# Sums of terms on TensorE: float32 transposes that accumulate in PSUM, for float32 products with the identity

**Profiler page.** One profiled execution on the slowest core, in us unless ns is written; L12 is line 12 of the kernel. 1 busy time (PEld: TensorE's weight loads), 2 busy tenths in 40 slices (PEclk: granted clock), 3 DMA queues, 4 the chain that ended last, 5 costly groups with the idle time before them and its releaser, 6 DMA issues. The chain is left out here.

```text
span 1533.2 us, 30342 instructions
## 1 busy us (share of the span) xinstructions
PE 1358.5 (89%) x8412; PEld 946.7 (62%) x8413; DVE 974.4 (64%) x2140; ACT 495.4 (32%) x956; POOL 490.3 (32%) x533
## 2 busy tenths in 40 slices
PE   2778999999999952898999896999999999997897
PEld 1567788888888842455555553666666666664454
DVE  2677888888888845566776664444444444442688
ACT  1112222222222111244344342444444444443232
POOL 1455656566666620333333331000000000001563
PEclk9899999999999975899999998999999999999999
DMA  4234464646454422465555662222222222222897
GB/s 133 81 108 129 125 179 130 182 128 179 134 177 131 142 88 108 173 196 189 191 191 198 200 200 88 76 82 84 87 83 84 86 82 82 82 82 81 309 335 254
DMA packets 105569, 217.27 MB, mean 142 GB/s; under 512 B 13152, under 2 KB 13152, under 8 KB 105536
## 3 DMA queue, kind: packets, MB, share of 16 engines
q1 hardware_dynamic: 89376, 161.68, 34.0%
q0 software_dynamic: 16160, 55.19, 10.6%
HBM read 122.37 MB, written 94.45 MB: 141 GB/s over the span
## 5 line engine op out<-in xcount | busy, mean ns | idle before, releaser
L575 PE MATMUL a_ps_y<-a_kv,a_toep 128*128 128x288 f32 x1280 | 338.7, 422 | 40.1 <-DVE a_prods L765 37.6
L575 PEld LDWEIGHTS a_ps_y<-a_kv,a_toep 128*128 128x128 f32 x1280 | 247.2, 197 | 109.0 <-issue 37.6
L986 PE MATMUL e_ps_gu<-gu_hi,e_xT 128*128 x1152 | 282.4, 314 | 0.0
L965 POOL DMA_INDIRECT l_g<-y_sorted,slots x64 | 64.3, 1005 | 523.4 <-POOLq L794 484.9
L510 POOL TENSOR_TENSOR a_halves<-a_prods 128x512 f32<-128x512 f32 x128 | 175.4, 1380 | 142.3 <-DVE a_prods L765 142.1
L986 PE MATMUL s_ps_gu<-shared_gu_hi,s_xT 128*128 128x352 f16 x768 | 191.0, 318 | 11.0 <-DMA s_xT<-xT_rows 11.0
L986 PE MATMUL e_ps_gu<-gu_lo,e_xT 128*128 x576 | 180.7, 314 | 0.0
L1093 DVE SCALAR_TENSOR_TENSOR e_hid<-e_ps_gu,scales,e_gated 128x352 f32<-128x352 f32 x72 | 42.0, 584 | 172.3 <-PE e_ps_gu L986 172.3
L986 PEld LDWEIGHTS e_ps_gu<-gu_hi,e_xT 128*128 128x128 f16 x1152 | 113.1, 98 | 52.9 <-issue 0.4
L1022 PE MATMUL e_ps_y<-down_hi,e_hT 128*128 (+1 forms) x432 | 140.3, 379 | 1.0 <-ACT e_hT L1061 1.0
L986 PE MATMUL s_ps_gu<-shared_gu_lo,s_xT 128*128 128x352 f16 x384 | 122.1, 318 | 0.0
(11 more groups left out here) (174 smaller groups left out, 2286.5 us busy)
## 6 DMA issues: line engine op xcount, KB each, us to landing
x_sorted<-a_zero SPq DMA_DIRECT2D x72, 256.0 KB, 4.9
e_x<-x_sorted SPq DMA_DIRECT2D x72, 256.0 KB, 2.6
y_sorted<-e_y SPq DMA_DIRECT2D x72, 256.0 KB, 2.0
a_c_in<-in_ctx SPq DMA_DIRECT2D x32, 256.0 KB, 5.9
a_x_in<-in_x SPq DMA_DIRECT2D x32, 256.0 KB, 5.7
a_toep<-kpad SPq DMA_DIRECT2D x32, 256.0 KB, 5.9
a_x_again<-in_x SPq DMA_DIRECT2D x32, 256.0 KB, 3.5
x_rows<-a_x SPq DMA_DIRECT2D x32, 256.0 KB, 3.1
```

The lines of the kernel that those rows point to most:

```text
L575: mm = pe.matmul(out, toep[:, u, t], kv[:, u, r, :].rearrange("p b n -> p (b n)"), start=(ib == 0), stop=(ib == lb))
L965: pool.indirect_dma_start(out=g[:, m % SL, k, :], out_offset=None, in_=y_dram[:, :], in_offset=bass.IndirectOffsetOnAxis(ap=slots[:, k, t: ...
L986: mm = pe.matmul(out, xT[:, x_slot(w), a, kb, :], b[:, bass.ds(e, 1), kb, k * F:(k + 1) * F].rearrange("p a f -> p (a f)"), start=(kb == 0 ...
```

**Starting point.**

| | before |
|---|---|
| time, median of 3 runs | 1534.68 us (1531.59 to 1534.95) |
| profiled execution, its time | 1534.91 us |
| its span | 1533.2 us |
| TensorE busy (PE) | 1358.5 us, 89% |
| weight loads (PEld, beside PE) | 946.7 us, 62% |
| VectorE busy (DVE) | 974.4 us, 64% |
| ScalarE busy (ACT) | 495.4 us, 32% |
| GpSimd busy (POOL) | 490.3 us, 32% |
| sums of terms (L589, 896 records) | 105.4 us busy, mean 275 ns |
| convolutions (L575, 1280 records) | 338.7 us busy, mean 422 ns |

**Reference program.**

```python
kv = jnp.einsum('bhil,bhjl->bijhl', k_, v_)
y = irfft(rfft(kv, n=2 * L) * rfft(ssm_kernel, n=2 * L), n=2 * L)[..., :L]   # causal convolution along l
out = y + kv * D[None, None, None, :, None]
out = jnp.einsum('bijhl,bhil->bjhl', out, q_)                                  # sum over i
x = x + out
```

**Patch.** The sums of terms are issued in transpose mode. The stationary operand (a term), the moving operand (the identity), the accumulation flags and the order stay.

```diff
                     for k in range(terms):
                         mm = pe.matmul(ps_sum[:, lb * P:(lb + 1) * P], halves[:, u, lb, k, :], ident[:, :],
-                                       start=(k == 0), stop=(k == terms - 1))
+                                       start=(k == 0), stop=(k == terms - 1), is_transpose=True)
                 mm.then_inc(summed, 1)
```

**Effect.** Run time went up by 0.64%.

| | before | after |
|---|---|---|
| time, median of 3 runs | 1534.68 us | 1543.13 us (1541.88 to 1544.75) |
| ratio to before, 95% interval | | 1.0064 [1.0048, 1.0079] |
| profiled execution, its time | 1534.91 us | 1543.13 us |
| its span | 1533.2 us | 1541.4 us |
| TensorE busy | 1358.5 us | 1327.8 us |

The change makes the kernel slower: the medians lie 8.45 us apart, and the ratio of the runs is 1.0064. In the profiled executions 7.1 us of the 8.2 us between the spans are there when the router's count starts, so they arise in the attention. TensorE has 30.7 us less work in the records, but its convolutions, which weren't touched, take 12.7 us more, and it idles 41.6 us more ahead of them.

A forecast was written before the change was run, and what follows sets the result against it. TensorE was taken to bound the attention, a VectorE loop almost as long: of 1.7 us per head leaving TensorE, 0.25 us gained over some 26 heads, 6.5 us in all, giving 1528 us, range 1518 to 1536.

The forecast's parts named there:

- the gaps are short, so I give it little: Attention: TensorE's idle gaps after the change were called too short for the clock to fall much; slower got 0.09.
- way to slower: Attention: gaps and transposes bring the clock to 0.86, 13.4 us of work per head becomes 15.5, kernel 1548 us; slower 0.09.
- wait for other things and gain nothing: First heads of the attention, TensorE busy 48.08 of 60 us: they wait for other things, so no gain.
- a gain of 0.25 us per steady head, 6.5 us in all: Attention: of about 1.7 us per head leaving TensorE, 0.25 us reaches the period, over some 26 heads 6.5 us.
- The loop through VectorE: Attention, per head: weighing 7.48 us, slack 0.39, convolution start to next weighing 7.17; 14.65 us, 14.8 with semaphore and weight load.
- The price of the sums: Attention, sums of terms: 28 records in 3.29 us per head become fourteen transposes of 0.11 us each, 1.5 us.
- 59.52 of 60 us busy: Attention before the change: TensorE looks like the bound, at granted clock 1.00, a head every 15.04 us.
- The idle time of 1.2 us: Attention, ahead of the third block: TensorE will idle near 1.2 us per head after the change.

**Why the prediction was wrong.**

Forecast were 1528 us, at most 1536; measured were 1543.13 us, a ratio of 1.0064 where a gain of 0.4% was expected.

The attention works head by head; a head's convolution comes in four blocks of positions, and TensorE may start the third only when VectorE has weighed the first. The first seven heads are called early here, the 22 behind them steady.

**The main cause is TensorE's clock.** The change takes 1.6 us per head from TensorE. In the early heads VectorE, which prepares the shared expert's weights there, ends last, so TensorE only waits longer: 3.34, 3.15 and 3.04 us ahead of three of these third-block convolutions where it had waited 1.75, 0.72 and 1.39. Behind these waits the granted clock was 0.51 to 0.72 for 1.00, and the convolutions took 8.72, 9.91 and 10.00 us for 7.03 to 7.06. That is 7.5 us of loss, and the seventh head ended 7.59 us later than before. With the transposes issued twice, so that TensorE was as long busy as before, these three convolutions took 7.03 to 7.06 us and the kernel 1534.13 us (ratio 0.9992). With half as many float32 products and no transpose mode in the sums, it took 1545.86 us (1.0071). So the freed time is enough for the loss, and transposes that fill the time don't bring it. In the steady heads the same was shown by a filled wait: with the change and the convolution's Toeplitz matrix loaded earlier, TensorE waited 1.12 us in each of them and the kernel took 1553.25 us; with that wait filled by products that nobody uses it took 1530.69 us.

**Step that failed first: the clock, of which the prediction said "the gaps are short, so I give it little".** The prediction had this mechanism as its way to slower, with 1548 us, and had the row that spoke for it, a clock of 0.86 where TensorE was busy 48.08 of 60 us in the early heads. It priced it for the steady heads, where the clock stayed near 1.00 after the change (0.97 to 1.00 in the windows of 60 us from 220 to 520 us). It put nothing on the early heads, of which it said that they "wait for other things and gain nothing". Work taken from an engine that already waits lengthens its wait, and there that cost 7.5 us.

**Step that failed second: a gain of 0.25 us per steady head, 6.5 us in all.** The gain was 0.00: 22 heads took 336.24 us after and 336.31 before (0.08 us a head without one slow convolution that lost 1.7 us, told below). The loop through VectorE, the time from weighing one head's last block over the first block of the next to the next last block, was sized rightly, 14.8 us foreseen and 14.72 us seen; of the 0.1 to 0.2 us in it for a semaphore and a weight load, for which the prediction named no row, 0.07 us showed. The price of the sums was right as well, 1.5 us foreseen, 1.69 us seen from the first start to the last end. Missing was a second loop: the load of the Toeplitz matrix, which the convolution needs, stands in SyncE's queue behind a load that waits until the head's result is added to x (`add_x`), and lands so late that every other head takes 15.4 to 16.1 us. This loop paced the kernel before as well, where TensorE's wait for it was 0.5 us at most: moving that load alone, without the change, gave 1529.03 us (0.9977) and steady heads of 15.03 us. The prediction took 59.52 of 60 us busy for a bound by TensorE alone, and listed one loop. The idle time of 1.2 us that it foresaw ahead of the third block came in every steady head only with this load moved (1.12 us); in the changed kernel as it was, TensorE waited 26.3 us for the load instead, between 200 and 520 us.

**The rest.** Two later falls of the clock cost 1.7 us each in the profile after: a convolution of the first two blocks at 449.88 us took 4.86 us for 3.17, and one at 531.82 us took 8.72 for 7.03. The kernel after is 9.06 us behind at the 30th head, 6.66 us at the last, and 7.1 us at the attention's end; what it gains back there isn't worked out. The last 1.1 us of the 8.2 us between the spans arose in the expert stages, which the change doesn't touch; no run isolates them.

**What to carry to other kernels.**

Before taking work from an engine, ask for each stretch which wait it will then reach earlier: on TensorE a longer wait can bring the clock down for the work behind it, and if that work is on the critical path the saving turns into a loss. A busy share of 99% doesn't show that an engine is the only bound; look for pairs of heads of unequal length, and for short waits that recur, before sizing a gain. Here the way to a gain was to move a DMA out from behind an unrelated wait (0.23% on the kernel before). With that, the change, and its wait filled, a steady head took 14.73 us for 15.03, but the kernel was no faster than with the DMA moved alone (0.9973 and 0.9970 for 0.9977).

**What the runs showed of the hardware.**

A float32 transpose of 128x128 leaves one record where a float32 product leaves two, and accumulates in PSUM at that price: 14 in 1.69 us for 28 records in 3.29 us.

With a wait of 1.12 us once per head, behind 8 transposes and the router's small products, the clock fell in 13 of the 22 steady heads of the kernel with the change and the early load of the Toeplitz matrix, and held in the other nine. In the kernel after, a wait of 2.31 us for the load, behind 18 transposes, was followed by a convolution at full speed (297.81 us, 3.17 us). One of 1.96 us (449.88 us) was not, though another of 1.96 us (328.19 us) was. In the early heads waits of 1.94 and 2.31 us, in the kernel with the filling products, were followed by convolutions of 7.03 and 7.06 us, and waits of 2.46 and 2.53 us, in the one with half of the terms, by 8.58 and 8.75 us. So the length of one wait alone doesn't tell whether the clock falls; what does, no run here isolates.

In the steady heads the wait filled with transposes kept the clock at 1.00 as well as the wait filled with products (1530.24 and 1530.69 us), and with every sum's transposes issued twice, 28 a head for 28 records of products, the three early convolutions ran at full speed as before (7.03 to 7.06 us). The Trainium skill, "TensorE: Matmul & The Clock Gate", Part 4, says that the full clock doesn't engage for transpose mode, which doesn't count as busy in the same way. These rows don't agree with it; one early convolution, of 8.72 us behind the filling transposes and 7.03 us behind the products, would fit it, and no run isolates that one.
